# Projection stage of a sequence layer: values computed token by column, stores counted by buffer

## What was changed

The values are no longer computed as columns x tokens and turned. For each of a chunk's four 128-token tiles, the tokens' slice is the stationary operand and the 256 columns of the value weights stream past it: 24 matmuls of 256 columns, which leave 128 tokens x 256 columns, two tiles to a PSUM bank. ScalarE copies two banks straight into the rows that are stored. The transpositions, the intermediate `v_t` and VectorE's copies are gone. PSUM is dealt out anew: four banks for queries and keys, two sets of two banks for values. The store of the values is issued ahead of the other two. Each set of buffers has its own count of stores, so a chunk waits for the stores of the chunk two before it. TensorE's loop over the chunks is written out; the other engines keep theirs.

```diff
--- before.py
+++ after.py
@@ -702,15 +702,13 @@
 BIG = -1.0e37
-def stage_qkv(nc, held, zh, zl, raw, w_in, routing, ready, z_rows, scattered, qk_high, qk_low, v_tok, ident, ntok):
+def stage_qkv(nc, held, zh, zl, raw, w_in, routing, ready, z_rows, scattered, qk_high, qk_low, v_tok, ntok):
     CH = ntok // CHUNK
-    HIGH0, LOW0 = 6, 4
+    TILES = CHUNK // P
+    LOW0, V0 = 4, 4
     with ExitStack() as ctx:
         def sb(n, shape, dt):
             return held.enter_context(nc.sbuf_tensor("qkv_" + n, shape, dt))
@@ -722,30 +720,29 @@
         w_low = sb("w_low", [P, 3, KT, D], F32R)
         high = [sb(f"high{i}", [P, 4, CHUNK], F32R) for i in range(2)]
         low = [sb(f"low{i}", [P, 4, CHUNK], F32R) for i in range(2)]
-        v_t = sb("v_t", [P, 2, CHUNK], F32)
-        v_rows = [sb(f"v_rows{i}", [P, 4, HEADS, HD], F32) for i in range(2)]
-        ps = ctx.enter_context(nc.psum_tensor("qkv_ps", [P, 6, CHUNK], F32))
-        v_ps = ctx.enter_context(nc.psum_tensor("qkv_v_ps", [P, 2, CHUNK], F32))
+        v_rows = [sb(f"v_rows{i}", [P, TILES, D], F32) for i in range(2)]
+        ps = ctx.enter_context(nc.psum_tensor("qkv_ps", [P, 4, CHUNK], F32))
+        v_ps = [ctx.enter_context(nc.psum_tensor(f"qkv_v_ps{i}", [P, 2, CHUNK], F32)) for i in range(2)]
         w_rounded, w_split = sem("w_rounded"), sem("w_split")
         proj_ready, high_ready, low_ready = sem("proj_ready"), sem("high_ready"), sem("low_ready")
-        turned, v_ready = sem("turned"), sem("v_ready")
-        stored = held.enter_context(nc.semaphore("qkv_stored"))
+        v_done, v_ready = sem("v_done"), sem("v_ready")
+        stored = [held.enter_context(nc.semaphore(f"qkv_stored{i}")) for i in range(2)]
         block = ctx.enter_context(nc.Block())
         @block.sync
         def _(sp):
-            sp.sem_inc(stored, 16)
+            for par in range(2):
+                sp.sem_inc(stored[par], 16)
             with sp.Fori(0, CH // 2, 1) as half:
-                c0 = half * 2
                 for par in range(2):
-                    c = c0 + par
+                    c = half * 2 + par
+                    sp.wait_ge(v_ready, V0 + c * 2 + 2)
+                    sp.dma_start(v_tok.rearrange("(t p) n -> p t n", p=P)[:, bass.ds(c * TILES, TILES), :],
+                                 v_rows[par][:, :, :]).then_inc(stored[par], 16)
                     sp.wait_ge(low_ready, LOW0 + c * 4 + 4)
                     for dst, src in ((qk_high, high[par]), (qk_low, low[par])):
                         sp.dma_start(dst.rearrange("(j p) n -> p j n", p=P)[:, :, bass.ds(c * CHUNK, CHUNK)],
-                                     src[:, :, :].bitcast(F32)).then_inc(stored, 16)
-                    sp.wait_ge(v_ready, 1 + c * 2 + 2)
-                    sp.dma_start(v_tok.rearrange("(t p) n -> p t n", p=P)[:, bass.ds(c * 4, 4), :],
-                                 v_rows[par][:, :, :, :].rearrange("p t h e -> p t (h e)")).then_inc(stored, 16)
+                                     src[:, :, :].bitcast(F32)).then_inc(stored[par], 16)
         @block.gpsimd
         def _(pool):
@@ -758,74 +755,71 @@
         @block.tensor
         def _(pe):
-            pe.sem_inc(turned, 1)
             pe.wait_ge(w_split, 3)
-            with pe.Fori(0, CH, 1) as c:
-                for j, (which, ct) in enumerate(((2, 0), (2, 1), (0, 0), (0, 1), (1, 0), (1, 1))):
-                    if j < 2:
-                        pe.wait_ge(high_ready, HIGH0 + c * 6 - 6 + j + 1)
-                    else:
-                        pe.wait_ge(low_ready, LOW0 + c * 4 - 4 + j - 1)
+            for c in range(CH):
+                par = c % 2
+                for i in range(TILES):
+                    if i % 2 == 0 and c >= 2:
+                        pe.wait_ge(v_ready, V0 + c * 2 - 4 + i // 2 + 1)
+                    tok = slice(c * CHUNK + i * P, c * CHUNK + (i + 1) * P)
+                    n = 0
+                    for k in range(KT):
+                        for z, w in ((zh, w_high), (zh, w_low), (zl, w_high)):
+                            last = nc.tensor.matmul(v_ps[par][:, i // 2, i % 2 * D:(i % 2 + 1) * D], z[:, k, tok],
+                                                    w[:, 2, k, :], start=(n == 0), stop=(n == 5))
+                            n += 1
+                    if i % 2 == 1:
+                        last.then_inc(v_done, 1)
+                for j in range(4):
+                    if c >= 1:
+                        pe.wait_ge(low_ready, LOW0 + c * 4 - 4 + j + 1)
                     n = 0
                     for k in range(KT):
                         for w, z in ((w_high, zh), (w_high, zl), (w_low, zh)):
-                            last = nc.tensor.matmul(ps[:, j, :], w[:, which, k, ct * P:(ct + 1) * P],
-                                                    z[:, k, bass.ds(c * CHUNK, CHUNK)], start=(n == 0), stop=(n == 5))
+                            last = nc.tensor.matmul(ps[:, j, :], w[:, j // 2, k, j % 2 * P:(j % 2 + 1) * P],
+                                                    z[:, k, c * CHUNK:(c + 1) * CHUNK], start=(n == 0), stop=(n == 5))
                             n += 1
                     last.then_inc(proj_ready, 1)
-                pe.wait_ge(high_ready, HIGH0 + c * 6 + 2)
-                pe.wait_ge(v_ready, 1 + c * 2)
-                for ct in range(2):
-                    for j in range(4):
-                        last = nc.tensor.transpose(v_ps[:, ct, j * P:(j + 1) * P], v_t[:, ct, j * P:(j + 1) * P],
-                                                   ident[:, :])
-                    last.then_inc(turned, 1)
         @block.scalar
         def _(act):
-            act.sem_inc(high_ready, HIGH0)
+            act.sem_inc(v_ready, V0)
             act.wait_ge(w_in, 48)
             for i in range(3):
                 nc.scalar.activation(w_high[:, i, :, :], raw[:, i, :, :], ACT.Copy).then_inc(w_rounded, 1)
             with act.Fori(0, CH // 2, 1) as half:
-                c0 = half * 2
                 for par in range(2):
-                    c = c0 + par
-                    act.wait_ge(turned, 1 + c * 2)
-                    for j in range(2):
-                        act.wait_ge(proj_ready, c * 6 + j + 1)
-                        nc.scalar.activation(v_t[:, j, :], ps[:, j, :], ACT.Copy).then_inc(high_ready, 1)
-                    act.wait_ge(stored, 16 + c0 * 48)
+                    c = half * 2 + par
+                    act.wait_ge(stored[par], 16 + half * 48)
+                    for i in range(2):
+                        act.wait_ge(v_done, c * 2 + i + 1)
+                        nc.scalar.activation(v_rows[par][:, 2 * i:2 * i + 2, :],
+                                             v_ps[par][:, i, :].rearrange("p (t n) -> p t n", t=2),
+                                             ACT.Copy).then_inc(v_ready, 1)
                     for j in range(4):
-                        act.wait_ge(proj_ready, c * 6 + j + 3)
-                        nc.scalar.activation(high[par][:, j, :], ps[:, j + 2, :], ACT.Copy,
+                        act.wait_ge(proj_ready, c * 4 + j + 1)
+                        nc.scalar.activation(high[par][:, j, :], ps[:, j, :], ACT.Copy,
                                              scale=(HD ** -0.5 if j < 2 else 1.0)).then_inc(high_ready, 1)
         @block.vector
         def _(dve):
             dve.sem_inc(low_ready, LOW0)
-            dve.sem_inc(v_ready, 1)
             for i in range(3):
                 dve.wait_ge(w_rounded, i + 1)
                 nc.vector.tensor_tensor(w_low[:, i, :, :], raw[:, i, :, :], w_high[:, i, :, :].bitcast(F32),
                                         ALU.subtract).then_inc(w_split, 1)
             with dve.Fori(0, CH // 2, 1) as half:
-                c0 = half * 2
                 for par in range(2):
-                    c = c0 + par
-                    dve.wait_ge(stored, 16 + c0 * 48)
+                    c = half * 2 + par
+                    dve.wait_ge(stored[par], 16 + half * 48)
                     for j in range(4):
-                        dve.wait_ge(high_ready, HIGH0 + c * 6 + j + 3)
-                        nc.vector.scalar_tensor_tensor(low[par][:, j, :], ps[:, j + 2, :],
+                        dve.wait_ge(high_ready, c * 4 + j + 1)
+                        nc.vector.scalar_tensor_tensor(low[par][:, j, :], ps[:, j, :],
                                                        (HD ** -0.5 if j < 2 else 1.0), high[par][:, j, :].bitcast(F32),
                                                        ALU.mult, ALU.subtract).then_inc(low_ready, 1)
-                    for ct in range(2):
-                        dve.wait_ge(turned, 1 + c * 2 + ct + 1)
-                        nc.vector.tensor_copy(v_rows[par][:, :, ct * 8:ct * 8 + 8, :],
-                                              v_ps[:, ct, :].rearrange("p (t h e) -> p t h e", t=4, h=8)
-                                              ).then_inc(v_ready, 1)
-    return stored, 16 + 48 * CH
```

(6 more changed lines are left out.)

## What the kernel has to compute

```python
q = (x @ wq).reshape(b, s, H, hd)      # x: normalized tokens, 4096 x 256; H = 16, hd = 16
k = (x @ wk).reshape(b, s, H, hd)
v = (x @ wv).reshape(b, s, H, hd)
scores = jnp.einsum('bqhd,bkhd->bhqk', q, k) / np.sqrt(hd)
...
o = jnp.einsum('bhqk,bkhd->bqhd', attn, v).reshape(b, s, d)
```

## Baseline

| what | value |
|---|---|
| time, median of 3 runs (lowest to highest) | 3651.72 us (3645.89 to 3653.27) |
| the profiled execution's own time / its span | 3650.17 us / 3648.4 us |
| TensorE busy over the span | 3411.0 us (93%) |
| projections: first matmul (us from the span's start) | 2361.27 |
| projections: first store issued | 2373.71 |
| projections: last chunk's stores issued from / to | 2453.97 / 2457.15 |
| 512-column projection matmuls, start to start, full clock | 0.23 us |
| scatter of token rows: 64 issues, start to start | 1.27 us |
| stores of one chunk | 1024 + 1024 + 512 KB |
| high parts / low parts / values, issue to landing (median) | 5.3 / 8.1 / 9.4 us |
| instruction fetch over the whole span | 160 packets, 2.62 MB, 0.3% of the DMA engines |

### Its profile

One profiled execution on the slowest core, in us unless ns is written; L12 is line 12 of the kernel. 1 busy time (PEld: TensorE's weight loads), 2 busy tenths in 40 slices (PEclk: granted clock), 3 DMA queues, 4 the chain that ended last, 5 costly groups with the idle time before them and its releaser, 6 DMA issues. The chain is left out here.

```text
span 3648.4 us, 54400 instructions
## 1 busy us (share of the span) xinstructions
PE 3411.0 (93%) x19977; PEld 2050.8 (56%) x19977; DVE 1380.2 (38%) x3243; ACT 1728.9 (47%) x2457; POOL 324.9 (9%) x412
## 2 busy tenths in 40 slices
PE   5999999999999999999999999378979999988997
PEld 3555555555555555555555555267845555557886
DVE  3221222222221122222122221335468778776565
ACT  4454444444444454445445444235526556554433
POOL 0010000010100000100000100150011111112211
PEclk9999999999999999999999999699969999999998
DMA  7000000100000100000100000483344434442212
GB/s 265 13 28 13 18 18 12 41 30 24 30 18 12 41 29 24 29 14 16 37 17 29 24 18 1 130 307 111 106 74 63 61 49 59 60 106 76 66 60 78
DMA packets 196141, 201.51 MB, mean 55 GB/s; under 512 B 87216, under 2 KB 164944, under 8 KB 194896
## 3 DMA queue, kind: packets, MB, share of 16 engines
q1 hardware_dynamic: 187600, 173.21, 18.2%
q0 software_dynamic: 8320, 25.17, 2.1%
HBM read 124.66 MB, written 73.40 MB: 54 GB/s over the span
## 5 line engine op out<-in xcount | busy, mean ns | idle before, releaser
L585 ACT ACTIVATE probs<-f_ps 128x1024 f32<-128x1024 f32 x1024 | 979.3, 1024 | 1099.7 <-PE f_ps L460 1099.7
L472 PE MATMUL acc<-probs,nat 128*64 128x512 f32 x4096 | 963.3, 602 | 0.0
L472 PEld LDWEIGHTS acc<-probs,nat 128*64 128x64 f32 x4096 | 259.8, 136 | 497.9 <-issue 388.0
L460 PE MATMUL f_ps<-uv_high 64*128 64x512 f32 x2048 | 443.8, 430 | 0.0
L1060 ACT ACTIVATE att_probs<-att_st 128x1024 f32<-128x1024 f32 (+3 forms) x388 | 297.5, 812 | 267.5 <-PE att_st L989 267.2
L460 PE MATMUL f_ps<-uv_low,uv_high 64*128 64x512 f32 x2048 | 403.9, 391 | 0.0
L460 PE MATMUL f_ps<-uv_high,uv_low 64*128 64x512 f32 x2048 | 401.6, 388 | 0.0
L972 PE MATMUL att_s<-att_k_stack,att_q_stack 96*128 96x512 f32 x836 | 301.1, 410 | 40.3 <-DMA att_q_stack<-qk_low 22.1
L1095 DVE CUSTOM_DVE_ANT_0 att_unused<-att_s,att_mask 128x128 bf16<-128x128 f32 (+3 forms) x554 | 254.5, 484 | 93.2 <-PE att_s L972 89.2
L637 DVE TENSOR_TENSOR total<-misc,total 128x512 f32<-128x512 f32 x125 | 86.4, 692 | 511.0 <-PE misc L490 511.0
L616 DVE TENSOR_SCALAR proj<-misc 128x512 f32<-128x512 f32 x128 | 88.5, 691 | 471.1 <-PE misc L502 471.1
(11 more groups left out here) (241 smaller groups left out, 4383.7 us busy)
## 6 DMA issues: line engine op xcount, KB each, us to landing
w<-packed_factors SPq DMA_DIRECT2D x64, 512.0 KB, 3.8
sorted_rows<-zeros SPq DMA_DIRECT2D x72, 128.0 KB, 1.9
moe_rows<-sorted_rows SPq DMA_DIRECT2D x72, 128.0 KB, 2.0
sorted_out<-moe_res SPq DMA_DIRECT2D x72, 128.0 KB, 1.7
att_k_stack<-qk_high SPq DMA_DIRECT2D x36, 256.0 KB, 5.7
att_q_stack<-qk_high SPq DMA_DIRECT2D x72, 128.0 KB, 5.5
packed_factors<-factor_records SPq DMA_DIRECT2D x8, 1024.0 KB, 8.2
qk_high<-qkv_high SPq DMA_DIRECT2D x8, 1024.0 KB, 5.3
```

Source lines behind the costliest of these rows:

```text
L460: last = nc.tensor.matmul(f_ps[:, RUN_OF[s][1], h, :], mine[part, kind, part_rows], other[part, 1 - kind, cols], start=(n == 0), stop=(n = ...
L472: last = nc.tensor.matmul(acc[h * R:(h + 1) * R, :], nat[par][:, kind, blk, h * R:(h + 1) * R], probs[:, n % 2, i, h, :], start=(blk == 0) ...
L585: nc.scalar.activation(probs[:, n % 2, i, :, :], f_ps[:, i, :, :], ACT.Sigmoid).then_inc(probs_ready, 1)
```

## Timing with the edit

About level: a run takes 0.14% less time than it did.

The changed kernel took 3646.01 us (median of 20 runs, 3642.47 to 3649.5), against 3650.61 us before (20 runs, 3645.42 to 3654.42): a ratio of 0.9986 with a 95% interval of 0.998 to 0.9993, so 4.6 us faster, with 2.6 to 7.3 us as the interval. The span of the profiled execution is 3645.9 us, against 3648.4 us.

A forecast was written before the change was run, and what follows sets the result against it. It took the projection stage to be bound by stores: full DMA engines move 28.9 MB in 83 us, to about 2457 us, so experts start 8 to 12 us earlier; 3652 less 10 is 3642 us, range 3635 to 3650 us.

The forecast's parts named there:

- The stores, not TensorE, bound this stage: Projection stage: chunks 2, 4 and 6 wait for stores of the chunk just before, 32.6 us in three waits.
- the shorter value path: Projections on TensorE: a chunk's values take 2.9 us, not 3.8 us; some 7 us over eight chunks, off the path.
- The sum of bytes: DMA engines from the first queries' store, about 2374 us: 28.9 MB at 347 GB/s is 83 us, ending about 2457 us.
- The expert stage should start 8 to 12 us earlier, since the barrier also comes earlier: Start of experts: 8 to 12 us earlier, as first rows' load (2465.3 us before), barrier and weight splits come earlier.
- Everything behind moves along unchanged: Stages after the experts' start: they keep their length, so 3652 us less 10 is 3642 us.
- The rival, instructions fetched through full DMA engines: TensorE's written-out chunk loop: fetches stall each chunk 2 to 3 us, total about 3662 us; chance of slower 0.04.

## Review

### Why the prediction was right, and where it was too high

The prediction said 3642 us, within 3635 to 3650, and faster. The kernel took 3646.0 us: inside the range, but 4.6 us faster where 10 were forecast. The ratio of 0.9986 is a gain of 0.14%, so what came is the case "within 0.2%", which had a chance of 0.28, and not "faster by over 0.2%", which had 0.68. About 8 us were gained up to the experts' first product, as forecast at the low end, and 3 to 4 of them were given back in attention, where the prediction put nothing. Part of the gap is the base: the forecast took its 10 us from 3652 us, the median of three runs, and twenty runs gave 3650.6.

**Main cause.** The gain comes from counting the stores by buffer. With the counts alone the kernel took 3641.7 us, 8.1 us under the kernel before (ratio 0.9976, 0.9967 to 0.9986); with the whole change but the old wait put back, it took 3649.47 us, no gain (0.9996, 0.9987 to 1.0005). One count for both buffers made chunks 2, 4 and 6 wait for the stores of the chunk just before, and in those stretches the DMA engines ran at 273, 278 and 216 GB/s in place of 347. With a count for each buffer they stay full from 2383 us on.

**"The stores, not TensorE, bound this stage": right.** The prediction had the shorter value path off the path. The new products of 256 columns start 0.12 us apart, as estimated, and the first two chunks' stores follow each other by 8.3 us in place of 9.1 us. That gave the whole change nothing in this stage: from the stage's first product to the experts' first it took 104.4 to 104.7 us with either value path, once the counts were there.

**The sum of bytes: right.** It forecast that 28.9 MB at 347 GB/s end at about 2457 us and let the experts load their first rows then. They did at 2458.0 us, in an execution in which the stage began 1.8 us late; between the first queries' store and that load the DMA engines moved 28.1 MB at 340 GB/s.

**"The expert stage should start 8 to 12 us earlier, since the barrier also comes earlier": a size at the low edge, and the bound not seen.** From the stage's first product to the experts' it took 7.8 us less in the first pair of profiles (112.3 and 104.5 us) and 8.2 us less in the second (112.5 and 104.4 us). The row load, from which the size was read, is not what the experts wait for. In all eight profiles their first product comes 15.6 to 16.5 us after the barrier opens. Most of that is VectorE's eight splits of weights, 13.4 to 14.2 us from the first to the last. In the changed kernel with a satisfied wait repeated 722 times on TensorE, whose barrier opened 20.8 us later, the first product came 20.7 us later, long after all stores and scatters had landed, and although the rows' load began 3.1 us behind the barrier in place of 6.2 us. And the barrier opened 96.3 us after the stage's first product before and 88.8 us after: 7.5 us, and no more, as GpSimd's drain behind its scatters now ended last (2451.7 us, with SyncE's last store issued at 2447.3 us). The prediction named no engine that would close the barrier; the 64 issues of scatters, 1.27 us apart, were there before the result to read the new bound from. The wait for rows that the profile shows (16.9 us before, 26.5 us after) is no measure of what the row load costs: in both kernels VectorE's splits ended 3 to 4 us after that wait.

**"Everything behind moves along unchanged": this step failed.** Attention, with the same code, took 557.6 to 558.2 us in three profiles with TensorE's loop over the chunks kept, and 560.2 to 562.0 us in four with it written out. The difference of the means is 3.2 us, and three waits, where the loop of attention returns to its head, differ by 3.4 us: 17.2, 18.2 and 17.2 us in total with the loop kept, 20.3, 20.2, 21.1 and 22.0 us with it written out. Without them attention takes 539.4 to 541.0 us in the three and 538.9 to 541.7 us in the four. The old value path with the loop written out, so that the code of attention stood at exactly the place it has in the changed kernel, had 22.0 us; the changed kernel with its code moved to 1024 instructions behind the old place, a whole number of blocks of 256, had 17.5 us again. So the place of the loop in TensorE's program, and not the way the values are computed, goes with these waits; each of the two decisive kernels has one profile. A single return costs 5.3 to 6.6 us at the old place and 5.7 to 8.3 us at the new one, twelve returns of each, so only the sums of three keep apart. Most instruction packets of the trace are 16 KB each (160 of them, 2.62 MB, in the kernel before), which is 256 instructions. Counted from the compiled program's start, the loop's head stands at instruction 37 of such a block in the kernel before, and in the moved one; in the changed kernel it stands at 187. The Trainium skill, "Runtime: NRT & Kernel Launch", section "Instruction fetch mechanics", says that instructions come in 16 KiB blocks, fetched ahead only in sequence, and that a taken branch to a block outside the engine's window waits for that block. The traces agree as far as they go: each return is one stop, in the branch instruction itself. That a head late in its block needs the next block sooner, and that this is what lengthens the stop, is argued here, not shown.

The total of attention is not settled by this. The kernel moved to 1024 had the short waits, and an attention of 560.5 us all the same, 543.0 us without them, the longest of the eight. The granted clock falls to 0.5 (1.2 GHz) 4 to 9 us behind each return, in which TensorE stood idle, and the three low stretches last differently by execution: 6.8, 6.8 and 10.2 us in the first profile of before, 10.2, 10.2 and 13.7 us in that of after, 6.8, 10.2 and 13.7 us in the moved kernel. They don't order the rest, though: the old value path at the new place had three of 10.2 us and the shortest rest, 538.9 us. What made the moved kernel's attention long stays open.

**The rival, instructions fetched through full DMA engines: not seen in the stage.** With the counts alone TensorE started its last projection product 75.6 us after its first, and with its loop written out besides 75.7 us. The price that went with writing out the loop came 400 us later, in another loop.

**The sum again.** In the two pairs of profiles 7.8 and 8.2 us were gained up to the experts' first product, and 3.8 and 2.6 us lost in attention, which leaves 4.0 and 5.6 us; the medians of the times have 4.6 us. The stage's first product alone came at 2363.1 and 2360.5 us in the two profiles of the changed kernel, so the sum agrees no closer than 2 to 3 us. Measured side by side, the whole change took 4.7 us more than the counts alone (3646.4 and 3641.7 us; the intervals of their ratios, 0.9981 to 0.9998 and 0.9967 to 0.9986, overlap slightly).

### What to carry to other kernels

Where two buffers share one count of stores, a wait meant for the buffer of two turns ago waits for the last turn as well; give each buffer its own count, and judge by whether the DMA share stays full, not by the sum of the waits, which here hardly fell (32.6 to 27.4 us). When the engine that closes a stage gets faster, look where every other engine's drain at the barrier ends: the latest of them is the new bound. And a loop written out ahead of another loop moves the other's code; compare the waits for "issue" at its returns before putting a gain or loss down to the arithmetic.

### What the runs showed that was not expected

- The place of a loop's code seems to count: TensorE's attention loop of 1872 instructions lost 17.2 to 18.2 us in its three returns at one place (17.5 us 1024 instructions further on, in one profile), and 20.2 to 22.0 us at another.
- Repeated waits that are already satisfied are not free: 722 in the source became 361 instructions of two waits each, which TensorE's sequencer went through from 2433.0 to 2472.2 us, one in 0.11 us.
- GpSimd's drain at the barrier waits for the scatters to land, and ends later where the DMA engines are full: 85.2 to 86.9 us after the stage's first product in the three profiles with gaps in the stores, 88.1 to 88.6 us in the five without, with the same 64 scatters.
